# A two-layer kernel whose first loads and first products go by halves of feature chunks

### Which function is being tuned?

```python
def cond_ref(x, ada_emb, base_layer, w1, b1, w2, b2, ln_g, ln_b):
    b, t, d = x.shape
    ae = layernorm(ada_emb, ln_g, ln_b)
    h = gelu(ae @ w1 + b1)
    x_a, x_b = split(h @ w2 + b2, 2, axis=-1)
    x_a, x_b = x_a.reshape(b, d, 8), x_b.reshape(b, d, 8)
    layer = base_layer[None] + einsum('bdr,bkr->bdk', x_a, x_b)
    return x + einsum('btc,bco->bto', x, layer)

def ffn_ref(y, weight, bias):
    w_fp8, w_scale = quant_fp8(weight)     # scale = min(448 / max|.|, 448)
    y_fp8, y_scale = quant_fp8(y)
    return bfloat16(y_fp8 @ w_fp8.T * (y_scale * w_scale) + bias)

x + ffn_ref(cond_ref(x, ...), weight, bias)
```

### What does the change do?

Base and the first tile are loaded and split by halves of the four input chunks k (0 and 1, then 2 and 3) instead of whole, base's splits by input chunks in place of output columns. TensorE's off-diagonal products of batch 0 follow these halves. The diagonal products stand in two pieces, one ahead of the sum of the hidden layer's parts and one behind it. The first half of batch 1 is loaded behind all of w2, in two pieces; ScalarE and VectorE split the first piece after the last product of w2 has been kept (ScalarE) and after the ranks' low parts (VectorE), the second piece between the b factors and batch 1's matrix. The order of `product(2)`, `product(3)` and the second half of batch 0 changes a little.

```diff
@@ block.sync
-            sp.dma_start(base_sb[:, :, :], base).then_inc(base_in, 16)
-            sp.dma_start(y[:, 0, :, 0:N], x[0, :, :, 0:N]).then_inc(x_in[0], 16)
+            for ks, base_landed, landed in ((slice(0, 2), base_part_in, x0_part_in), (slice(2, KC), base_in, x_in[0])):
+                sp.dma_start(base_sb[:, ks, :], base[:, ks, :]).then_inc(base_landed, 16)
+                sp.dma_start(y[:, 0, ks, 0:N], x[0, :, ks, 0:N]).then_inc(landed, 16)
...
                 if n == SLICES - 2:
-                    sp.wait_ge(w2_used, 1)
-                    sp.dma_start(y[:, 1, :, 0:N], x[1, :, :, 0:N]).then_inc(x_in[1], 16)
                     sp.wait_ge(w2_used, 2)
...
+            for ks, landed in ((slice(0, 2), x1_part_in), (slice(2, KC), x_in[1])):
+                sp.dma_start(y[:, 1, ks, 0:N], x[1, :, ks, 0:N]).then_inc(landed, 16)
             sp.dma_start(y[:, 1, :, N:T], x[1, :, :, N:T]).then_inc(x1_in, 16)
@@ block.scalar
-            act.wait_ge(base_in, 16)
-            for g in range(2):
-                cols = slice(D // 2 * g, D // 2 * (g + 1))
-                act.activation(layer_hi[:, :, cols], base_sb[:, :, cols], ACT.Copy).then_inc(layer_hi_ready, 1)
-            act.wait_ge(x_in[0], 16)
-            act.activation(part_hi[0][:, :, :], y[:, 0, :, 0:N], ACT.Copy).then_inc(x_hi, 1)
+            def first_tile(b, ks, landed, signal):
+                act.wait_ge(landed, 16)
+                act.activation(part_hi[0][:, ks, :], y[:, b, ks, 0:N], ACT.Copy).then_inc(signal, 1)
+            for g, (base_landed, landed, signal) in enumerate(((base_part_in, x0_part_in, x_part_hi), (base_in, x_in[0], x_hi))):
+                ks = slice(2 * g, 2 * g + 2)
+                act.wait_ge(base_landed, 16)
+                act.activation(layer_hi[:, ks, :], base_sb[:, ks, :], ACT.Copy).then_inc(layer_hi_ready, 1)
+                first_tile(0, ks, landed, signal)
...
             ranks_high(0)
-            split_x(1, 0, 1)
             ranks_high(1)
             keep_product(1)
+            act.wait_ge(y_mm, 2)
+            first_tile(1, slice(0, 2), x1_part_in, x_part_hi)
             for s in range(STACKS):
                 act.wait_ge(factor_mm, STACKS + s + 1)
                 act.activation(b_stack[:, s, :], ps[:, FACTOR_BANK[1] + s, :], ACT.Copy).then_inc(stack_hi, 1)
+            first_tile(1, slice(2, KC), x_in[1], x_hi)
@@ block.vector
-            (base's low part by columns, then the whole first tile's low part)
+            def first_tile(b, ks, at, split, signal):
+                dve.wait_ge(split, at)
+                dve.tensor_tensor(part_lo[0][:, ks, :], y[:, b, ks, 0:N], part_hi[0][:, ks, :].bitcast(f32), ALU.subtract)\
+                    .then_inc(signal, 1)
+            for g, (split, signal) in enumerate(((x_part_hi, x_part_lo), (x_hi, x_lo))):
+                ks = slice(2 * g, 2 * g + 2)
+                dve.wait_ge(layer_hi_ready, g + 1)
+                dve.tensor_tensor(layer_lo[:, ks, :], base_sb[:, ks, :], layer_hi[:, ks, :].bitcast(f32),
+                                  ALU.subtract).then_inc(layer_lo_ready, 1)
+                first_tile(0, ks, 1, split, signal)
...
             ranks_low(0)
-            split_x(1, 0)
             ranks_low(1)
+            first_tile(1, slice(0, 2), 2, x_part_hi, x_part_lo)
...
+                if m == 0:
+                    first_tile(1, slice(2, KC), 3, x_hi, x_lo)
@@ block.tensor
+            pe.wait_ge(layer_hi_ready, 1)
+            pe.wait_ge(x_part_hi, 1)
+            off_diagonal(layer_hi, part_hi, range(2), start=True)
+            pe.wait_ge(x_part_lo, 1)
+            off_diagonal(layer_hi, part_lo, range(2))
+            pe.wait_ge(layer_lo_ready, 1)
+            off_diagonal(layer_lo, part_hi, range(2))
             pe.wait_ge(layer_hi_ready, 2)
             pe.wait_ge(x_hi, 1)
-            for c, k in OFF_DIAGONAL:
-                base_mm(c, k, layer_hi, part_hi, 0, start=(k == (c == 0)))
+            off_diagonal(layer_hi, part_hi, range(2, KC))
+            pe.wait_ge(x_lo, 1)
+            off_diagonal(layer_hi, part_lo, range(2, KC))
...
-            pe.wait_ge(x_lo, 1)
-            for c, k in OFF_DIAGONAL:
-                base_mm(c, k, layer_hi, part_lo, 0)
+            pe.wait_ge(layer_lo_ready, 2)
+            off_diagonal(layer_lo, part_hi, range(2, KC))
...
-            pe.wait_ge(layer_lo_ready, 2)
-            for c, k in OFF_DIAGONAL:
-                base_mm(c, k, layer_lo, part_hi, 0)
+            diagonal(range(2))
             (the hidden layer's sum, four small products)
-            (all diagonal products)
+            diagonal(range(2, KC))
...
-            for n in range(PER_TILE - 1):
+            for n in range(2):
                 product(n)
             pe.wait_ge(x_lo, 2)
             second_half(0)
+            product(2)
+            second_half(1)
             product(3)
-            second_half(1)
+            second_half(2, range(1))
             finish_factors(0)
             product(4)
-            second_half(2)
+            second_half(2, range(1, KC))
...
-                pe.wait_ge(x_lo, 2 * b + h + 1)
+                if isinstance(b, int) and b == 1 and h == 0:
+                    pe.wait_ge(x_part_lo, 2)
+                else:
+                    pe.wait_ge(x_lo, 2 * b + h + 1)
...
+                            if isinstance(b, int) and b == 1 and h == 0 and c == 0 and k == 2:
+                                pe.wait_ge(x_lo, 3)
```

More of the change, by code:

```diff
@@ L156, in adaln_ffn @@
         x0_in = sem("x0_in")
+        x0_part_in = sem("x0_part_in")
+        base_part_in = sem("base_part_in")
+        x1_part_in = sem("x1_part_in")
         x1_in = sem("x1_in")
@@ L204, in adaln_ffn @@
         x_lo = sem("x_lo")
+        x_part_hi = sem("x_part_hi")
+        x_part_lo = sem("x_part_lo")
         y_mm = sem("y_mm")
@@ L576, in _ @@
                 .then_inc(ae_ready, 1)
-            for g in range(2):
-                cols = slice(D // 2 * g, D // 2 * (g + 1))
+            def first_tile(b, ks, at, split, signal):
[4 more added lines that the diff above has]
+                ks = slice(2 * g, 2 * g + 2)
                 dve.wait_ge(layer_hi_ready, g + 1)
-                dve.tensor_tensor(layer_lo[:, :, cols], base_sb[:, :, cols], layer_hi[:, :, cols].bitcast(f32),
+                dve.tensor_tensor(layer_lo[:, ks, :], base_sb[:, ks, :], layer_hi[:, ks, :].bitcast(f32),
                                   ALU.subtract).then_inc(layer_lo_ready, 1)
-            dve.wait_ge(x_hi, 1)
-            dve.tensor_tensor(part_lo[0][:, :, :], y[:, 0, :, 0:N], part_hi[0][:, :, :].bitcast(f32), ALU.subtract)\
-                .then_inc(x_lo, 1)
+                first_tile(0, ks, 1, split, signal)
             dve.wait_ge(small_in, 16 * 4)
@@ L881, in base_mm, with off_diagonal @@
                 return pe.matmul(ps[:, c, :], w_part[:, k, P * c:P * (c + 1)], x_part[h][:, k, :], start=start, stop=stop)
-            OFF_DIAGONAL = [(c, k) for c in range(KC) for k in range(KC) if k != c]
+            def off_diagonal(w_part, x_part, ks, start=False):
+                for k in ks:
+                    for c in range(KC):
+                        if c != k:
+                            base_mm(c, k, w_part, x_part, 0, start=(start and k == (c == 0)))
+            pe.wait_ge(layer_hi_ready, 1)
[5 more added lines that the diff above has]
+            off_diagonal(layer_lo, part_hi, range(2))
             pe.wait_ge(layer_hi_ready, 2)
             pe.wait_ge(x_hi, 1)
-            for c, k in OFF_DIAGONAL:
-                base_mm(c, k, layer_hi, part_hi, 0, start=(k == (c == 0)))
+            off_diagonal(layer_hi, part_hi, range(2, KC))
+            pe.wait_ge(x_lo, 1)
+            off_diagonal(layer_hi, part_lo, range(2, KC))
             pe.wait_ge(consts, 4)
@@ L907, in _, with diagonal @@
             last.then_inc(h_parts_mm, 1)
-            pe.wait_ge(layer_lo_ready, 2)
-            for c, k in OFF_DIAGONAL:
-                base_mm(c, k, layer_lo, part_hi, 0)
+            def diagonal(cs):
+                for c in cs:
+                    pe.wait_ge(diag_lo_ready, c + 1)
+                    base_mm(c, c, layer_hi, part_hi, 0)
+                    base_mm(c, c, layer_hi, part_lo, 0)
+                    last = base_mm(c, c, layer_lo, part_hi, 0, stop=True)
+                    if c % 2:
+                        last.then_inc(y_mm, 1)
+            diagonal(range(2))
             pe.wait_ge(h_parts_kept, 1)
```

### Where does the old version spend its time?

How to read it: one execution, slowest core, us unless ns; L and a number is a source line. 1 busy time by engine, 2 the same in 40 slices (tenths; PEclk the granted TensorE clock), 3 DMA queues, 4 the chain that set the end, 5 groups by cost and what they waited for, 6 DMA issues and landing times.

```text
span 297.0 us, 3321 instructions
## 1 busy us (share of the span) xinstructions
PE 277.0 (93%) x1301; PEld 191.8 (65%) x1307; DVE 185.2 (62%) x182; ACT 135.4 (46%) x124; POOL 35.1 (12%) x41
## 2 busy tenths in 40 slices
PE   0499999999999999999999999999999999999990
PEld 0366445557888887888888888888887444444430
DVE  2623004455986599867557647647615996999662
ACT  3436021337343746155255245335321799666670
POOL 1450000000000000000000000000000077990000
PEclk9999999999999999999999999999999999999998
DMA  6999999999970000499940000000893869999996
GB/s 240 373 417 423 418 423 409 404 383 428 432 325 0 2 1 0 165 472 353 291 135 0 0 0 0 0 0 0 300 365 94 371 128 249 270 239 291 402 418 270
DMA packets 12428, 70.49 MB, mean 237 GB/s; under 512 B 1776, under 2 KB 1776, under 8 KB 8064
## 3 DMA queue, kind: packets, MB, share of 16 engines
q1 hardware_dynamic: 10112, 61.93, 53.2%
q0 software_dynamic: 2304, 8.39, 12.1%
HBM read 53.53 MB, written 25.17 MB: 265 GB/s over the span
## 4 chain that ended last, share of the span: by engine, by line
PE 92%; DMA 3%; ACT 1%; DVE 1%; issue 1%; DVEq 0%; SPq 0%
PE ps L1057 52%; PE ps L1106 19%; PE ps L881 8%; PE ps L944 5%; DMA y<-in_x 3%; PE ps L1033 2%; PE ps L983 2%; PE ps L931 1%; PE ps L952 1%; PE ps L1093 1%; ACT part_hi L413 1%; ACT y L539 0%; DVEq L52 0%; PE ps L905 0%; PE ps L894 0%
## 5 line engine op out<-in xcount | busy, mean ns | idle before, releaser
L1057 PE MATMUL ps<-part_hi,layer_hi 128*128 128x512 f32 x224 | 87.4, 390 | 0.2 <-DVE layer_lo L774 0.2
L1057 PE MATMUL ps<-part_lo,layer_hi 128*128 128x512 f32 x224 | 87.2, 389 | 0.0
L1057 PE MATMUL ps<-part_hi,layer_lo 128*128 128x512 f32 x224 | 87.2, 389 | 0.0
L1106 PE MATMUL ps<-y,w_q 128*128 128x512 bf16 x250 | 57.7, 387 | 0.4
L676 DVE TENSOR_REDUCE tile_max<-y (+1 forms) x31 | 37.2, 1214 | 32.7 <-ACT y L453 32.7
L1057 PEld LDWEIGHTS ps<-part_hi,layer_hi 128*128 128x128 f32 x224 | 42.1, 188 | 9.5 <-issue 1.0
L1057 PEld LDWEIGHTS ps<-part_hi,layer_lo 128*128 128x128 f32 x224 | 42.0, 188 | 8.8
L1057 PEld LDWEIGHTS ps<-part_lo,layer_hi 128*128 128x128 f32 x224 | 42.1, 188 | 8.4
L1106 PEld LDWEIGHTS ps<-y,w_q 128*128 128x128 bf16 x256 | 24.2, 96 | 33.7 <-DVE y L820 0.7
L443 ACT ACTIVATE part_hi<-y 128x2048 fp32r (+1 forms) x15 | 28.7, 1916 | 24.7 <-PE ps L1057 24.7
L453 ACT ACTIVATE y<-ps 128x1024 f32 (+1 forms) x31 | 31.3, 1017 | 17.5 <-PE ps L1057 17.5
(11 more groups left out here) (111 smaller groups left out, 199.8 us busy)
## 6 DMA issues: line engine op xcount, KB each, us to landing
y<-in_w SPq DMA_DIRECT2D x18, 1024.0 KB, 10.9
y<-in_x SPq DMA_DIRECT2D x6, 2048.0 KB, 10.3
out<-y POOLq DMA_DIRECT2D x12, 512.0 KB, 8.1
y<-in_x SPq DMA_DIRECT2D x4, 1024.0 KB, 11.9
resid_a<-in_x SPq DMA_DIRECT2D x4, 1024.0 KB, 6.1
resid_b<-in_x SPq DMA_DIRECT2D x4, 1024.0 KB, 7.3
out<-resid_a SPq DMA_DIRECT2D x8, 512.0 KB, 8.4
out<-resid_b SPq DMA_DIRECT2D x7, 512.0 KB, 5.8
```

The lines of the kernel that those rows point to most:

```text
L1057: last = pe.matmul(ps[:, first_bank + c, :], w_part, x_part[h][:, k, :], start=(k == 0 and w_part is w_hi and x_part is part_hi), stop=(k ...
L1106: return pe.matmul(ps[:, 2 * j + h, :], w_q[:, k, P * j:P * (j + 1)], q(t, k, h), start=start, stop=stop)
```

### How long did it take before?

| | us |
|---|---|
| median of 3 runs | 299.27 (298.9 to 299.42) |
| the profiled execution's own time | 299.25 |
| span of the profile | 297.0 |
| TensorE (PE) busy | 277.0 (93% of the span) |
| VectorE (DVE) busy | 185.2 (62%) |
| ScalarE (ACT) busy | 135.4 (46%) |
| GpSimd (POOL) busy | 35.1 (12%) |
| read from and written to device memory | 53.53 MB and 25.17 MB |

### What was expected?

The prediction took TensorE time to bound almost everything, with w2's loads as floor for an earlier start: 299.27 less 2.3 gained at the eighth pair product plus 0.2 delay gives 297.2 us, range 295.9 to 298.4.

### What happened to the run time?

The kernel now needs 0.68% less time.

| | before | after |
|---|---|---|
| median, 6 runs each | 299.06 us (298.32 to 299.42) | 296.88 us (296.25 to 297.39) |
| ratio, 95% interval | | 0.9932 [0.9913, 0.9952] |
| profiled execution, own time and span | 299.25 and 297.0 | 297.39 and 295.3 |
| TensorE's first product | 11.39 | 8.19 |

The change saves 2.18 us between the medians. (By the interval of the ratio that is 1.4 to 2.6 us.) TensorE begins 3.20 us earlier. The first lines to compare are those of the timeline's first 27 us, kernel after; they answer to the earlier trace rows.

A forecast was written before the change was run, and what follows sets the result against it.

The forecast's parts named there:

- the loads set a floor: w2's loads at 404 to 423 GB/s let the sixth pair product start at 46.2 instead of 48.49, not at 44.5.
- the last slice of w2 must not stand behind batch 1: With x behind w2, four MiB after 46.2 land by about 56.5; with x in front, 2.6 us later.
- what follows is dense: TensorE dense for 10.68 us from sixth to eighth pair product, giving 56.9; batch 1's first product moves along, all after dense.
- the second MiB's 3.07 us gives half of each in about 1.55 us: At the start: base's first half near 4.7, x's near 6.3, TensorE near 7.4, about 4.0 us earlier.
- 2.3 was forecast: Gain at the eighth pair product: start at 56.9 instead of 59.17, so 2.3 us.
- the other 1.7 us turn into waits for w2 slices: Before the eighth pair product: 1.7 us of the 4.0 us earlier start become TensorE waits on w2's loads.
- a delay of 0.2 us by the pieces of batch 1: Behind the eighth pair product: pieces share ScalarE and VectorE with the b factors, delaying the layer by about 0.2 us.
- The forecast way to slower: Late pieces hold b factors and batch 1's first products over 3 us, ending at 300.2; chance of slower by over 0.2% 0.05.

### Why was the prediction right, and where its sum was off?

**The main cause.** Base and the first tile arrive in halves, so TensorE's first product starts at 8.19 instead of 11.39 us, and 1.66 to 1.86 us of that lead reach batch 1 (its first product at 66.40 and 66.20 in two profiles, 68.06 before), because batch 1's load no longer stands ahead of w2's last slices and TensorE's work is reordered to fit w2's arrival. The time fell from 299.06 to 296.88 us. No version that lacks the move or the new order gained: with the start by halves alone the kernel took 299.52 us, with the move of batch 1's load alone 299.35, and with both but TensorE's old order 298.83, beside 299.35, 299.35 and 299.22 for before. The move and the new order without the earlier start were not run together; that they would gain nothing is argued from the trace of before, where TensorE, once started at 11.39, stands idle for only 0.23 us up to batch 1.

**Right: the loads set a floor, and the last slice of w2 must not stand behind batch 1.** w2's 16 slices are used two at a time by eight pair products. The prediction said that w2's slices would stop TensorE at the sixth pair product near 46.2 and that with batch 1's load still in front the last slice would come 2.6 us later. After the change the twelfth slice lands at 46.69 and the product starts at 46.83; in a second profile the slice landed at 46.4 and the product started 0.2 us later, after other work. With the load put back in front the last slice landed at 59.2 in place of 56.6, 2.6 us later as forecast. TensorE waited 2.02 us for it, and the eighth pair product started at 59.34, where before starts it at 59.17.

**Right: what follows is dense.** The prediction moved all that follows along with the sixth pair product. From the sixth to the eighth TensorE took 10.68 us before and 10.68 after (46.83 to 57.51), and from there to batch 1's first product 8.89 and 8.89. Its part from there to its last product takes 221.3 and 221.5 us (68.06 to 289.31 and 66.40 to 287.89).

**Off: the first halves were taken to land sooner than they did.** The step "the second MiB's 3.07 us gives half of each in about 1.55 us" put base's first half at 4.7, x's at 6.3 and the start at 7.4. They landed at 5.70 and 6.98, and the start was 8.19: a lead of 3.2, not 4.0. A half of base came only 0.56 us before the whole had (6.26); base's transfer took 5.00 us from issue whole and 4.44 for its first half. The step kept the full rate for the pieces, and they didn't have it: from 3.5 to 4.5 us the queues moved 219 GB/s where before moved 426. With the start by halves alone it was 195, with the start whole and only batch 1's load moved 442. Why the pieces move at about half the rate there no run shows. The Trainium skill ("DMA: Bandwidth & Descriptors", section "Anatomy of one DMA — SWDGE (gpsimd) path") fits a fixed cost of about 2.0 us and then bytes at 436 GB/s, for the path of another engine; an estimate by it makes the half 1.2 us shorter than the whole. The trace shows 0.56, for loads issued by SyncE. The error cost next to nothing in the sum, which hung on the floor and not on the start.

**Off: the floor stood 0.5 us later.** The prediction took 46.20, the landing of the twelfth slice before, as given. After the change it is 46.69. The smaller pieces at the start cause this: the last slice, issued once the twelfth has landed, went out at 46.71, 46.43, 46.44 and 46.46 in the four profiles with both by halves and all of w2 loaded (the changed kernel twice, the start by halves alone, the change with TensorE's old order), and at 46.20 and 46.08 in the two with both whole (before, and with only batch 1's load moved). In the first 7.4 us those four moved 205 to 210 GB/s, these two 238 and 240. So the price is 0.2 to 0.6 us. Together with 0.14 us from landing to product this makes the lead 1.66 at the eighth pair product in that profile, where 2.3 was forecast.

**Half right at best: "the other 1.7 us turn into waits for w2 slices".** The 1.7 us are what the prediction took from its lead of 4.0 before batch 1. From the first pair product to the sixth before took 21.21 us and after 22.53, so 1.32 were lost there. In the same kernel with two slices fewer to load (it leaves their values out) the stretch took 21.79: 0.74 were waits on w2, and 0.58 belong to the new order, which the prediction left out. In a second profile of the changed kernel no wait on w2 is left and the stretch takes 21.78. There the lead of 3.26 us at the start was down to 2.43 at the first pair product, because more of the first products ran at half rate (11 against 7 in the profile of before), and 0.57 went to the new order: none to w2. The median with two slices fewer to load was 296.76 us, where 295.6 was expected had w2's waits been the loss, against 296.88 without. So how the lead is lost varies from run to run, and w2's landing is what it can't get past. Part of the 0.58 can be read in the trace of the kernel with two slices fewer: the twelve products of batch 0's second half that were cut in two groups take 0.91 and 2.26 in place of 2.95 us, and the four products that turn the factors take 0.74 in place of 0.47. Nine products stand ahead of these, not twelve, and VectorE's `a_own` ends at 45.07, just before they start at 45.12.

**Off: a delay of 0.2 us by the pieces of batch 1.** The stage times show none: with the pieces moved behind w2 in the kernel before, the stretch from the eighth pair product to batch 1's first, in which the b factors (one of the two low-rank factors) are split too, took 8.90 against 8.89 us. The forecast way to slower, pieces that hold up the b factors, did not occur. Forecast were 2.1 us net, measured 2.18 between medians and 2.00 the second time; the profiles say 1.66 and 1.86 on TensorE's side, so part of the closeness is luck. The lead is 0.6 and 0.4 us short of the forecast 2.3, the delay of 0.2 isn't there, and the rest is scatter: runs of before alone spread over 1.1 us (298.32 to 299.42). One part of it shows in the profiles. The time from TensorE's last product to the end of the span is 7.7 us before, 7.4 and 7.2 after, and goes from 6.9 to 7.8 over all eight.

### What carries over to other kernels?

When an engine can start earlier but a full queue of loads feeds it later, ask for each later load when it lands, and take the larger of "landed" and "engine gets there"; the lead at the end is the smallest lead on that way. A change of order in the loads can be worth nothing alone and all of the gain beside an earlier start, so test the parts alone and together. And put work that needs no load ahead of a product whose load is late. It isn't free: here the new order cost about 0.6 us of its own, but the sixth pair product came at 46.83 and 46.63 with it and at 48.42 without. Check, too, that loads cut into smaller pieces keep their rate.

### What did the runs show of the hardware?

**Behind an idle time of 2.0 us stood a lower clock, 3.5 us lost in all.** In the one profile with the start by halves alone, TensorE waited 2.02 us for a slice; then its granted clock was 0.72 for 2.7 us and 0.53 for 2.0 us, and the stretch to batch 1 took 1.44 us more (10.33 against 8.89). Waits of 0.55 and 1.11 us in the profile with the old order left it at 1.00. That the idle time brought the clock down is read from their order in time; no run varied it by itself.

**Pieces of half the size moved at about half the rate, at the kernel's start.** From 3.5 to 4.5 us, with base and the first tile in pieces of 512 KiB, the queues moved 195 to 238 GB/s in five profiles; with whole loads of 1 MiB they moved 426 to 442 in three. Base was complete at 8.27 in place of 6.26, the first tile at 9.61 in place of 9.33.

**The first products run at half rate, and how many varies.** Of the first six products of the kernel after each took 0.45 us on average (8.19 to 10.89), later ones 0.23. The windows grant 1.00 there, so this is read from the products' times. Over the eight profiles 7 to 14 products ran so (7 before, 8 and 11 in the two of the changed kernel, 14 with the old order). The second group of six took from 1.53 us, in the changed kernel with two slices fewer to load, to 2.56 with the old order, though both start within 0.02 us of each other. Rows of these two, timelines of TensorE, two slices fewer first:

```profile
10.91 1.69 PE L902 MATMUL ps<-part_lo,layer_hi 128*128 128x512 f32 x6
12.44 1.52 PE L902 MATMUL ps<-part_hi,layer_lo 128*128 128x512 f32 x6
13.79 1.52 PE L902 MATMUL ps<-part_hi,layer_hi 128*128 128x512 f32 x6
```

```profile
10.89 2.76 PE L899 MATMUL ps<-part_lo,layer_hi 128*128 128x512 f32 x6
13.45 1.94 PE L899 MATMUL ps<-part_hi,layer_lo 128*128 128x512 f32 x6
15.23 1.53 PE L899 MATMUL ps<-part_hi,layer_hi 128*128 128x512 f32 x6
```

They are 1.44 us apart at the end of the third group (13.79 and 15.23), and the first pair product starts at 24.01 and 25.46, with the same instructions up to there. The Trainium skill ("TensorE: Matmul & The Clock Gate", section "Part 1: The HAM clock gate") says that the number of slow products at a kernel's start varies from run to run; the traces agree. A difference of under 1.5 us between two profiles at the first pair product thus proves nothing about the kernels, which is why the stretches above are counted from there on.
